# Attention values reordered by GpSimd before they are stored, and loaded in 512-byte runs

**Trace summary.** The page is one execution under the profiler, slowest core; times in us unless marked ns, Lnnn a source line. Parts: engine busy times, 40 slices in busy tenths (PEclk is TensorE's granted clock), DMA queues, the critical chain, the costliest instruction groups (busy, mean ns, idle before and its releaser), DMA issues.

```text
span 544.8 us, 11871 instructions
## 1 busy us (share of the span) xinstructions
PE 418.4 (77%) x3585; PEld 310.9 (57%) x3585; DVE 385.8 (71%) x1411; ACT 312.2 (57%) x945; POOL 197.3 (36%) x302
## 2 busy tenths in 40 slices
PE   0052689836476474877999997999997999997997
PEld 0042578725354243654775775775775775775676
DVE  6688779998689754747747777746777756777732
ACT  1040444413523464757785897785897785897761
POOL 5037667664434567311007721007722031222000
PEclk9997789957899786879999999999999999999999
DMA  4589999679998799794859982759972756241011
GB/s 137 53 220 425 401 309 320 204 182 405 411 400 310 300 256 260 225 158 95 268 102 266 285 176 43 274 106 264 304 151 52 274 104 138 37 85 51 1 40 39
DMA packets 147142, 110.77 MB, mean 203 GB/s; under 512 B 115379, under 2 KB 129379, under 8 KB 141704
## 3 DMA queue, kind: packets, MB, share of 16 engines
q1 hardware_dynamic: 129408, 52.60, 37.4%
q0 software_dynamic: 11728, 52.59, 27.1%
q10 hardware_dynamic: 5944, 4.84, 3.4%
HBM read 93.08 MB, written 43.02 MB: 250 GB/s over the span
## 4 chain that ended last, share of the span: by engine, by line
PE 45%; DMA 20%; DVE 11%; ACT 8%; issue 7%; POOL 4%; ACTq 2%; SPq 1%; POOLq 0%; DVEq 0%
PE bank L794 10%; PE bank L775 8%; PE bank L763 7%; PE bank L713 5%; DMA arena<-block_rows 4%; PE bank L727 4%; ACT ring L1359 3%; PE bank L746 3%; DMA arena<-in_L_cond_k_blocks,slot_now 2%; PE bank L719 2%; DMA arena<-in_x 2%; ACTq L1217 2%; DMA arena<-merged_v,slot_now 2%; DMA arena<-in_L_cond_v_blocks,w_idx 2%; DMA arena<-v_keys 2%
## 5 line engine op out<-in xcount | busy, mean ns | idle before, releaser
L597 POOL TENSOR_TENSOR ring<-mask_wide,cols 128x176 f32<-128x176 f32 x128 | 63.3, 496 | 170.3 <-DVE ring L1125 159.0
L1359 ACT ACTIVATE ring<-ring 128x176 f32<-128x176 f32 x192 | 82.8, 432 | 66.3 <-DVE ring L1125 66.0
L1125 DVE CUSTOM_DVE_ANT_0 ring<-bank,ring 128x176 f32<-128x176 f32 x192 | 55.2, 337 | 58.4 <-PE bank L763 58.1
L1147 DVE TENSOR_SCALAR ring<-ring 128x176 f32<-128x176 f32 x256 | 81.6, 360 | 4.5
L775 PE MATMUL bank<-ident,ring 128*88 128x128 f32 x512 | 74.5, 284 | 7.8 <-ACT q_area L1369 6.8
L775 PEld LDWEIGHTS bank<-ident,ring 128*88 128x88 f32 x512 | 53.3, 126 | 28.4 <-DVE ring L1147 14.5
L763 PE MATMUL bank<-arena,qT_ph 32*64 32x176 f32 x1024 | 54.8, 329 | 5.4 <-DVE ring L1125 2.5
L763 PEld LDWEIGHTS bank<-arena,qT_ph 32*64 32x64 f32 x1024 | 33.3, 135 | 23.0 <-issue 11.2
L652 PE MATMUL bank<-wqkv,ring 128*128 128x256 f32 x128 | 34.3, 416 | 14.9 <-ACT ring L1260 14.9
L794 PE MATMUL bank<-ring,arena 88*64 88x128 f32 x512 | 36.8, 288 | 11.6 <-DMA arena<-v_keys 7.2
L794 PEld LDWEIGHTS bank<-ring,arena 88*64 88x64 f32 x512 | 28.8, 142 | 24.7 <-issue 16.7
(11 more groups left out here) (218 smaller groups left out, 866.6 us busy)
## 6 DMA issues: line engine op xcount, KB each, us to landing
arena<-v_keys SPq DMA_DIRECT2D x128, 88.0 KB
v_keys<-arena SPq DMA_DIRECT2D x36, 256.0 KB, 4.1
block_rows<-arena POOLq DMA_DIRECT2D x3, 2048.0 KB, 7.9
arena<-block_rows POOLq DMA_DIRECT2D x3, 2048.0 KB, 13.2
x_T<-ring SPq DMA_DIRECT2D x16, 256.0 KB, 4.0
q_T<-ring SPq DMA_DIRECT2D x16, 256.0 KB, 7.1
qT_ph<-q_T SPq DMA_DIRECT2D x8, 512.0 KB, 4.3
xT_ph<-x_T SPq DMA_DIRECT2D x16, 256.0 KB, 3.2
```

What stands on the lines that cost most here:

```text
L597: g.tensor_tensor(masks[b % 8], mask_wide[:, bass.ds(at, KEYS)], cols[:, 15:16].broadcast_to([P, KEYS]), op=ALU.add).then_inc(S["mask_read ...
L1125: v.tensor_tensor_reduce(out=shifted[b % 4][:, j, :], in0=bank[j][:, KEYS * i:KEYS * i + KEYS], in1=masks[b % 8], scale=-1.0, scalar=3.0e3 ...
L1147: v.tensor_scalar(normed[b % PR][:, j, :], probs[b % PR][:, j, :], p_inv[:, 2 * b + j:2 * b + j + 1], 1.0, ALU.mult, ALU.mult).then_inc(S[ ...
L1359: s_.activation(probs[b % PR][:, j, :], shifted[b % 4][:, j, :], ACT.Exp, scale=-1.0, bias=neg_max[:, 2 * b + j:2 * b + j + 1], accum_out= ...
```

**Timings so far.**

| | us |
|---|---|
| median of 3 runs | 545.53 (541.23 to 549.19) |
| profiled execution | 546.59 |
| its span in the trace | 544.8 |
| PE busy | 418.4 (77%) |
| DVE busy | 385.8 (71%) |
| ACT busy | 312.2 (57%) |
| POOL busy | 197.3 (36%) |
| DMA packets | 147142, of them 115379 under 512 B; 110.77 MB |

**Reference program.**

```python
# G = 4 key/value groups, HD = 32, BLOCK = 16 keys a block, blocks are (G, BLOCK, HD)
k_blocks = k_blocks.at[blk, :, off, :].set(k.transpose(0, 2, 1, 3))
v_blocks = v_blocks.at[blk, :, off, :].set(v.transpose(0, 2, 1, 3))
k_all = k_blocks[block_tables].transpose(0, 2, 1, 3, 4).reshape(Bx, G, -1, HD)
v_all = v_blocks[block_tables].transpose(0, 2, 1, 3, 4).reshape(Bx, G, -1, HD)
qg = q.reshape(Bx, G, GSZ, Tx, HD)
scores = jnp.einsum('bghtd,bgsd->bghts', qg, k_all) * SCALE
scores = jnp.where(allowed[:, None, None, :, :], scores, -jnp.inf)   # window of 128 keys
p = jax.nn.softmax(scores, axis=-1)
o = jnp.einsum('bghts,bgsd->bghtd', p, v_all).reshape(Bx, H, Tx, HD)
```

**Modification.** Values now pass through one more buffer on chip. GpSimd copies each 8 KB row of v_raw from (group, key, element) to (key, group, element) and stores it itself, for every phase; SyncE stores no values any more. A store writes runs of 8 KB (4 KB where the row is turned in two halves, u = 1), and a load reads 512 B a key and batch instead of 128 B a key, batch and group, in 2 issues a part instead of 8. The first phase's turned rows lie in the part of the arena that later holds vK; those of later phases lie in the buffers of the sorted keys, which VectorE and ScalarE now fill only after all values of that phase are stored. The gathers keep their places.

```diff
-        v_keys = dram("v_keys", [P, RSP * ROW_G])
-        v_keys_by_key = v_keys.rearrange("n (k d) -> k n d", d=HD)
-        v_keys_by_slot = v_keys.rearrange("(b g) (u q e) -> u g b q e", g=G, u=3, q=4)
+        v_keys = dram("v_keys", [PH, PB, RSP * ROW_B])
+        v_keys_by_key = v_keys.rearrange("h b (k e) -> h k b e", e=KV)
+        v_keys_by_slot = v_keys.rearrange("h b (u q e) -> h u b q e", u=3, q=4)
...
+        v_perm0 = arena[:, 17920:24064].rearrange("p (u e) -> p u e", u=3)
+        v_perm_even = tables[:, :, :, :].rearrange("p a i d -> p (a i d)")
+        v_perm_odd = [spare[:, :], wqkv[:, :, :].rearrange("p a b -> p (a b)")]
...
-            def store_values(ph):
-                sp.wait_ge(S["v_merged_in"], 16 * 3 * (ph + 1))
-                for u in range(3):
-                    for g in range(G):
-                        sp.dma_start(v_keys_by_slot[u, g], v_raw[:, u, ROW_G * g:ROW_G * g + ROW_G]).then_inc(S["v_stored"], 16)
-
-            def load_values(part, lo, hi):
-                for m in range(lo, hi):
-                    n0 = 32 * part + 8 * m
-                    for c in range(2):
-                        sp.dma_start(vK[0:KC, c, n0:n0 + 8, :], v_keys_by_key[c * KC:c * KC + KC, n0:n0 + 8, :]
-                                     ).then_inc(S[f"v_part{part}"], 16)
+            def load_values(ph, part, c):
+                sp.dma_start(vK[0:KC, c, 32 * part:32 * part + 32, :].rearrange("p (b g) d -> p b (g d)", g=G),
+                             v_keys_by_key[ph, c * KC:c * KC + KC, 8 * part:8 * part + 8, :]).then_inc(S[f"v_part{part}"], 16)
...
                 if more:
                     sp.wait_ge(S["s_done"], ph * PB + 25)
                     load_q(ph + 1, 0)
-                    for part in (2, 3):
-                        sp.wait_ge(S[f"v_part{part}"], 16 * 8 * (ph + 1))
-                    store_values(ph + 1)
-                    sp.wait_ge(S["v_stored"], 16 * 3 * G * (ph + 1))
-                    load_values(0, 0, 2)
+                    sp.wait_ge(S["v_stored_even"], 16 * (ph + 1))
+                    sp.wait_ge(S["v_stored"], 48 * (ph + 2))
+                    load_values(ph + 1, 0, 0)
...
             load_q(0, 0)
-            sp.wait_ge(S["v_stored0"], 16 * 3 * G)
-            load_values(0, 0, 4)
+            sp.wait_ge(S["v_stored"], 16 * 3)
+            for c in range(2):
+                load_values(0, 0, c)
             load_q(0, 1)
-            load_values(1, 0, 4)
+            for c in range(2):
+                load_values(0, 1, c)
...
+            def turn_values(dst, src, lo, hi, count, to, done="v_stored"):
+                g.tensor_copy(dst.rearrange("p (o g d) -> p g o d", o=hi - lo, g=G),
+                              src.rearrange("p (g o d) -> p g o d", g=G, o=BLK)[:, :, lo:hi, :]).then_inc(S["v_sorted"], 1)
+                pool.wait_ge(S["v_sorted"], count)
+                pool.dma_start(to[:, :, KV * lo:KV * hi], dst).then_inc(S[done], 16)
+
+            def sort_values(ph, u):
+                done = 4 * ph - 1
+                to = v_keys_by_slot[ph, u]
+                if u == 1:
+                    for half in range(2):
+                        turn_values(v_perm_odd[half], v_raw[:, u], 8 * half, 8 * half + 8, done + 2 + half, to)
+                else:
+                    turn_values(v_perm_even, v_raw[:, u], 0, BLK, done + 1 + 3 * (u // 2), to, "v_stored" if u else "v_stored_even")
...
             for u in range(3):
-                for i in range(G):
-                    pool.dma_start(v_keys_by_slot[u, i], v_raw[:, u, ROW_G * i:ROW_G * i + ROW_G]).then_inc(S["v_stored0"], 16)
+                turn_values(v_perm0[:, u], v_raw[:, u], 0, BLK, u + 1, v_keys_by_slot[0, u])
...
-                        if b == 4 and later:
-                            pool.wait_ge(S["v_stored"], 16 * 3 * G * ph)
-                        elif b == 4:
-                            pool.wait_ge(S["v_stored0"], 16 * 3 * G)
...
+                        if b == 19:
+                            pool.wait_ge(S["v_merged_in"], 16 * 3 * (ph + 2))
+                            pool.wait_ge(S["ktr_done"], 12 * (ph + 1))
+                        if b == 24:
+                            pool.wait_ge(S["v_stored_even"], 16 * (ph + 1))
+                        if b in (19, 21, 24):
+                            sort_values(ph + 1, (19, 21, 24).index(b))
...
-                                pe.wait_ge(S[f"v_part{b // 8}"], 16 * 8 * (ph + 1))
+                                pe.wait_ge(S[f"v_part{b // 8}"], 16 * 2 * (ph + 1))
...
                 if u < 2 and later:
                     dve.wait_ge(S["ktr_done"], 12 * ph)
+                    dve.wait_ge(S["v_stored_even"], 16 * ph)
+                    dve.wait_ge(S["v_stored"], 48 * (ph + 1))
```

More of the change, by code:

```diff
@@ L244, in build @@
             merged_k_out merged_v_out slots_out slots_back q_in0 q_in1 x1_unit0 x1_unit1
-            k_orig_in k_merged_in v_orig_in v_merged_in v_stored v_stored0 v_part0 v_part1 v_part2 v_part3 slots_now k_sorted0 k_sorted1 ktr_done ktr_moved0 ktr_moved1 mask_ready s_done shifted_done exp_done inv_done norm_done pt_done pt_moved av_done
+            k_orig_in k_merged_in v_orig_in v_merged_in v_sorted v_stored v_stored_even v_part0 v_part1 v_part2 v_part3 slots_now k_sorted0 k_sorted1 ktr_done ktr_moved0 ktr_moved1 mask_ready s_done shifted_done exp_done inv_done norm_done pt_done pt_moved av_done
             o_moved0 o_moved1 y_done y_moved lo_done lo_moved x3_done x3_moved l3_done l3_moved out_done0 out_done1
@@ L406, in phase @@
                     sp.wait_ge(S["av_done"], ph * PB)
-                    load_values(2, 0, 2)
+                    load_values(ph, 2, 0)
                     for i in range(4, 8):
                         store(ph - 1, i)
-                        load_values(*((2, 2, 4), (3, 0, 2), (3, 2, 3), (3, 3, 4))[i - 4])
+                        if i < 7:
+                            load_values(ph, *((2, 1), (3, 0), (3, 1))[i - 4])
                     sp.wait_ge(S["x3_done"], 8 * ph)
@@ L414, in phase @@
                 else:
-                    load_values(2, 0, 4)
+                    for c in range(2):
+                        load_values(0, 2, c)
                     load_x1(ph, 0)
-                    load_values(3, 0, 4)
+                    for c in range(2):
+                        load_values(0, 3, c)
                     load_x1(ph, 1)
@@ L431, in phase @@
                     if more:
-                        load_values(*((0, 2, 4), (1, 0, 2), (1, 2, 4))[i])
+                        load_values(ph + 1, *((0, 1), (1, 0), (1, 1))[i])
                 if more:
@@ L1332, in sort_keys @@
                     act.wait_ge(S["ktr_done"], 12 * ph)
+                    act.wait_ge(S["v_stored_even"], 16 * ph)
+                    act.wait_ge(S["v_stored"], 48 * (ph + 1))
                 if u == 2:
```

**Effect.** Faster: a run takes 1.0% less time than it did.

The kernel after takes 542.81 us (median), the kernel before 546.19 us in the same comparison; the ratio is 0.990 (95% interval 0.988 to 0.993), or about 5 us less (546.2 x 0.0096 = 5.2). The medians are over all twenty executions of each kernel, the ratio leaves out the slow ones. The profiled execution took 542.77 us, its span 541.0 us.

What follows compares the result with a forecast made beforehand. The prediction took TensorE's wait for the first values as the limit at the start of attention, with later phases not waiting for values. 14.4 us removed, less 2 us staying late, gave about 12.5 us less: 533 us, range 526 to 543.

Steps and rivals of the forecast that it cites:

- What bounds the kernel, and where the gain falls: Start of attention: TensorE waits 7.2 us for first values, once; in later phases a load of values ends no wait.
- The gross gain of 14.4 us: First phase: late steps and slow value matmuls, 14.4 us together, can go, as loads land before TensorE is ready.
- The price of the turns: Ahead of the first phase: three GpSimd turns of 2.13 us each issue the last store some 2 us later.
- A busier GpSimd should change nothing in the later phases: Later phases: 6.4 us of turns each, on a mostly idle engine, and fewer packets should change nothing.
- The step from fewer packets to the end of the waits: First phase: same bytes in a quarter of the packets should land before TensorE is ready, near 208 us.
- The rival, turns that starve VectorE of masks: Three phases: GpSimd loses its mask lead, stalling VectorE 6.4 us each; slow stores keep first wait; 558 us; slower: 0.05.
- The sum: First phase: 14.4 us of late steps and slow matmuls, less 2 us for what stays late: about 12.5 us less.
- 3.4 us of slow matmuls behind the two waits: First phase: value matmuls at 1.97 against 1.02 us, 1.7 us over after the first wait, about 1.7 after the second.

Runs made afterwards that it cites:

- the four kernels: First phase's gathers begun five batches later, after values parts 0 and 1 landed: kernel before 0.991; kernel after 0.999, with first turns later 1.001, without any turns 0.992.

**Why the prediction was too optimistic: the layout gave 9 us, not 14.4, and the turns took back 3.8.**

The prediction said 533 us, 12.5 us less. The kernel became about 5 us faster (ratio 0.990, interval 0.988 to 0.993). The direction was right, the size was off by more than half. The main cause of what was measured: in the first attention phase TensorE waits less for the values, which without any turning is worth 9 us (ratio 0.983, interval 0.978 to 0.989), and the turns on GpSimd, which hold VectorE while they run, take 0.7% back, 3.8 us. The 0.7% came out twice, with the gathers of the next phase in their place (0.990 against 0.983) and with them held back (0.999 against 0.992), each time with an uncertainty nearly as large (0.6 and 0.5%).

1. **What bounds the kernel, and where the gain falls: right.** The prediction said that only the first phase waits for values. In the profile after, the first phase is 13.7 us shorter (77.4 against 91.0 us), no wait for v_keys is left, and the value matmuls at its start run in 1.02 us, where two sets of them had taken 1.97. No later phase gained from the new loads, as it said.

2. **The gross gain of 14.4 us: mis-sized, and this is the larger miss.** It was read from one trace, as late steps and slow matmuls, on the assumption that a quarter of the packets would bring the values in before TensorE is ready for them, near 208 us. Timed, the layout alone gave 9 us (6 to 12 by its interval). In the traces that came true only where the start was late. In the profile after the first score came 6.7 us later than before, and no wait is left. With no turns in the first phase the first score came at 199.3 us again, and TensorE waited 2.8 us where the second part is first used; the clock granted from 220 to 230 us was 0.83, and the phase took 79.4 us instead of 77.4. With no turns at all, in the longest of six executions, TensorE waited 8.3 us for the first part. So the 512 B loads did not by themselves remove the waits.

3. **The price of the turns: mis-sized, 2 us for 3.8, and for the wrong reason.** The prediction counted GpSimd's own time: the last store is issued some 2 us later (it was 2.5: 192.6 us against 190.1), on an engine that is mostly idle. It left out that the copies reach another engine. During the three copies of the start (1.9 us each) VectorE's operations on SBUF took 1.55, 2.96 and 2.65 us instead of 0.69, 0.75 and 0.69, so the first score came 5.0 us later by them. Beginning the copies later gave these operations their length back, but the kernel took 0.993 of the time before (0.990 to 0.997) and was no faster than the change as made. In the phases the operations that normalise the probabilities took 90.8 us in all, against 81.6 before and 81.1 without the later turns. Operations with an operand in PSUM did not change: the one that masks and shifts the scores took 0.337 and 0.336 us. The Trainium skill, "SBUF — State Buffer", section "Who interferes with whom", says that VectorE and GpSimd share a pair of SBUF ports, that whichever issues first holds it for its whole instruction, and that VectorE contends for it with two SBUF inputs or in a two-port mode. The durations agree with a pair held for a whole copy; which of the two came first cannot be read off the start times here, as the rotation's last operation is shown 0.19 us ahead of its copy (190.23 and 190.42 us) and still ended after it.

4. **"A busier GpSimd should change nothing in the later phases": wrong, by little.** The second and third phase took 166.1 us together, against 164.9 before and 165.1 without the later turns. Dropping the later turns alone gave 0.986 (0.982 to 0.991), dropping those of the start alone 0.989 (0.983 to 0.995); both intervals overlap that of the kernel after, so how the 3.8 us divide between the start and the phases stays open.

5. **The step from fewer packets to the end of the waits: wrong about the cause.** The prediction gave the lateness of the loads to their packets. With the 128 B loads unchanged and only the first phase's gathers held until two parts of the values had landed, both waits of the kernel before went in the profiled execution: the value matmuls started at 209.24 and, for the second part, at 221.91 us, instead of 215.84 and 235.08, and the kernel took 0.991 of the time before, the same gain as the whole change. So the waits came from the values and the twelve gathers for the next phase being in the queues at once: with the gathers held no trace of the four kernels has a wait for values, and with the new layout alone only those with a late start have none. The Trainium skill, "DMA: Bandwidth & Descriptors", section "Why small descriptors are slow (HBM only)", puts a fixed cost on each packet. The profiles agree in sign, and the effect is small: the two large queues took 59.5% of the DMA engines' time (28.5 and 31.0) against 64.5% (37.4 and 27.1), though packets under 512 B fell from 115379 to 23683.

6. **The rival, turns that starve VectorE of masks: not in this kernel.** The prediction priced it at 558 us, but 6.4 us in each of three phases are 19.2, which on 545.5 would give 565. In the profile of the change as made GpSimd keeps its lead and VectorE waits for no mask. With the gathers held back two traces do show such waits, 3.3 us where the first turns also begin later and 4.1 us where nothing is turned at all, so it is the hold and not the turns that uses up the lead.

7. **What the sum left out: the clock.** The sum counted 3.4 us of slow matmuls behind the two waits, and nothing for stalls that the change itself could add. The same 733 matmuls of the first phase took 71.3 us before (granted clock 0.89) and 67.2 after (0.98). They took 73.1 us (0.88) in the kernel with the first turns begun later and the gathers held, where VectorE waited for masks and for copies, and 72.1 us (0.90) in the change with only the gathers held. That is 5 to 6 us more than in the change as made, about as much as the gain. It is what the traces show of why the two remedies do not add up (the gathers held gave 0.991 alone, the change 0.990, both together 0.999); no run sets the clock apart from the stalls ahead of it.

What stays open: why moving the first turns out of VectorE's way, which restored its rotation operations to 0.69 us, did not make the kernel faster (0.993, interval 0.990 to 0.997). In its trace the first score came only 3.8 us earlier (202.2 us), and TensorE then waited 3.0 us for the second part of the values, as it did for 2.8 us without the first turns; that this is the whole reason was argued, not shown. The 2.0 us that the last phase lost in the profile after go with a granted clock of 0.83 over ten microseconds. The turns are not needed for it, as a last phase of 89.9 us appears in kernels with all of them; what lowered the clock there is unexplained.

**What to carry to other kernels.**

A copy moved to an idle GpSimd is not free when VectorE works on SBUF at the same time: add its duration to VectorE's path, and look for a stretch where VectorE reads PSUM or waits. When a load is late, see first what else was issued in the same microseconds: here holding the next phase's gathers back gave the old layout as much as the new layout with its extra copies. A wait at the start of a phase hides the delays ahead of it and behind it, so its length in one trace is not yet the gain: 14.4 us were read here and 9 came. And when a wait seems cured, check that the work behind it did not simply start later.

**What was not expected of the hardware.**

A VectorE operation that meets a GpSimd copy in SBUF does not slow down in proportion, it waits for the copy's end: pairs of 0.53 us took up to 2.5 us beside a copy of 1.9 us. And a stall of TensorE of 2.8 us cost more than its length: after it the same eight transposes took 1.93 us instead of 1.08, at a granted clock of 0.83 of full speed over those ten microseconds, part of them at the lower of its two levels (1.2 instead of 2.4 GHz).
